# Self-attention tail of a Perceiver block: the division by the sums, the inverse roots and the order of the last stage

### What is the reference?

```python
x = x + cross_attention(layernorm(x), ctx, mask)          # 16 heads, 2048 keys, 2 rows of 128 tokens
# self-attention, 16 heads of 16, causal
qkv = (layernorm(x) @ w_qkv).reshape(B, S, 3, H, D)
q, k, v = qkv[:, :, 0], qkv[:, :, 1], qkv[:, :, 2]
q = q * rsqrt(sum(q * q, -1) + 1e-6);  k = the same        # then rope on the even heads
logits = where(causal, einsum('bshd,bthd->bhst', q, k) * q_gain, min)
y = einsum('bhst,bthd->bshd', softmax(logits), v).reshape(B, S, Dm)
x = x + y @ w_out
x = x + experts(layernorm(x))                              # 8 experts, top 2, gates from a router
```

### What was edited?

The probabilities of self-attention are no longer multiplied by the inverse sums. The inverse sums are written out over the 256 columns of y, transposed on TensorE (`R`), copied, and multiplied into the transposed y (`yT`, now on VectorE). The inverse roots of the unit norm are one `pow` on GpSimd (`root`); the three Newton steps go. For row 1 the sums of the exponentials are taken by VectorE (`Z`) and not by the exponential, the first two copies of transposed probabilities (`T0`, `T1`) are on VectorE, and `rope` goes from GpSimd to VectorE. The orders of the tail's lists are new.

```diff
         def pool_step(pool, name, b):
             if name == "x1":
+                norm_root(pool, 1, b)
                 pool.wait_ge(proj_added, G * (b + 1))
                 pool.memset(vz[b][:, :, :], 0.0)
                 pool.memset(qkz[b][:, :, :], 0.0).then_inc(s_("qkz_clear"), 1)
-                norm_root(pool, 1, b)
+            elif name == "root":
+                pool.wait_ge(s_("norm_sums"), b + 1)
+                pool.tensor_tensor(norm_s[b][:, 2, :], norm_s[b][:, 1, :], minus_half[:, 0:1].broadcast_to([P, 2 * SH]), ALU.pow)\
+                    .then_inc(s_("root_y"), 1)
...
             elif name == "qk":          # ScalarE
                 act.wait_ge(s_("qk_pe"), b + 1)
+                act.activation(sq[b][:, :], bank(B_BANK), ACT.Square).then_inc(s_("squares"), 1)
                 act.activation(qk_c[b][:, :], bank(B_BANK), ACT.Copy).then_inc(s_("qk_copied"), 1)
-                act.activation(sq[b][:, :], bank(B_BANK), ACT.Square).then_inc(s_("squares"), 1)
...
                 for n in range(4 * g, 4 * g + 4):          # ScalarE, S
-                    last = act.activation(sm1[b][:, n, :], sm1[b][:, n, :], ACT.Exp, bias=stat_s[:, b, 1, n:n + 1],
-                                          accum_out=stat_s[:, b, 2, n:n + 1])
+                    if b == 0:
+                        last = act.activation(sm1[b][:, n, :], sm1[b][:, n, :], ACT.Exp, bias=stat_s[:, b, 1, n:n + 1],
+                                              accum_out=stat_s[:, b, 2, n:n + 1])
+                    else:
+                        last = act.activation(sm1[b][:, n, :], sm1[b][:, n, :], ACT.Exp, bias=stat_s[:, b, 1, n:n + 1])
...
-            elif name == "yT":
-                act.wait_ge(s_("self_y"), 4 * b + 4)
-                act.activation(yT[b][:, :], bank(B_BANK, DC * P), ACT.Copy).then_inc(s_("yT_ready"), 1)
+            elif name == "R":
+                act.wait_ge(s_("inv_turned"), b + 1)
+                act.activation(rT[b][:, :], bank(R_BANK[b][0], DC * P), ACT.Copy).then_inc(s_("inv_copied"), 1)
...
-            elif name[0] == "N":        # VectorE
+            elif name[0] == "T":
+                g = int(name[1])
+                dve.wait_ge(s_("self_pT"), 4 * b + g + 1)
+                dve.tensor_copy(p1T[b][:, g % 2, :, :].rearrange("p r t -> p (r t)"), bank(T_BANK[b][g])).then_inc(s_("pT_copied"), 1)
+            elif name[0] == "Z":
                 g = int(name[1])
                 dve.wait_ge(s_("self_exp"), 4 * b + g + 1)
-                dve.reciprocal(stat_s[:, b, 3, 4 * g:4 * g + 4], stat_s[:, b, 2, 4 * g:4 * g + 4]).then_inc(s_("self_inv"), 1)
+                dve.tensor_reduce(stat_s[:, b, 2, 4 * g:4 * g + 4], sm1[b][:, 4 * g:4 * g + 4, :], AX.X, ALU.add).then_inc(s_("self_sum"), 1)
+            elif name == "R":
+
+                dve.wait_ge(s_("self_exp"), 4 * b + 4)
                 if b > 0:
-                    over_sum(dve, g, b)
+                    dve.wait_ge(s_("self_sum"), 4)
+                inv_v = inv_b[b][:, :].rearrange("p (c g odd d) -> p c g odd d", c=DC, g=4, odd=2)
+                sum_v = stat_s[:, b, 2, :].rearrange("p (g c odd) -> p g c odd", g=4, c=DC)
+                for c in range(DC):
+                    last = dve.reciprocal(inv_v[:, c], sum_v[:, :, c, :].unsqueeze(3).broadcast_to([P, 4, 2, SD]))
+                last.then_inc(s_("self_inv"), 1)
+            elif name == "yT":
+                dve.wait_ge(s_("inv_copied"), b + 1)
+                dve.wait_ge(s_("self_y"), 4 * b + 4)
+                dve.tensor_tensor(yT[b][:, :], bank(B_BANK, DC * P), rT[b][:, :], ALU.mult).then_inc(s_("yT_ready"), 1)
...
             elif name[0] == "T":        # TensorE
                 g = int(name[1])
-                pe.wait_ge(s_("norm_dve") if b else s_("norm_pool"), g + 1)
+                pe.wait_ge(s_("self_exp"), 4 * b + g + 1)
...
+            elif name == "R":
+                pe.wait_ge(s_("self_inv"), b + 1)
+                pe.wait_ge(s_("pT_copied"), 4 * b + R_BANK[b][1])
+                for c in range(DC):
+                    mm = pe.transpose(bank(R_BANK[b][0])[:, c * P:(c + 1) * P], inv_b[b][:, c * P:(c + 1) * P], ident[:, :])
+                mm.then_inc(s_("inv_turned"), 1)
...
-            run_tail(pool, pool_step, ("x1", "rope", "proj"))
+            run_tail(pool, pool_step, ("x1", "root", "proj"))
...
             run_tail(pe, pe_step, [
-                ("gu", 2), ("down", 0), "hT1", ("gu", 3), "qk", "v", ("down", 1), ("gu", 4), ("gu", 5), "qkTa",
-                "qkTb", ("down", 2), "S0", ("down", 3), "T0", ("gu", 6), "T1", "Y1", "T2", "T3", "Y3",
-                "proj", ("down", 4), ("gu", 7), "hT2", "router", ("down", 5), ("gu", 8), ("down", 6), ("gu", 9),
+                ("gu", 2), ("down", 0), "hT1", "qk", "v", ("gu", 3), ("down", 1), "qkTa", "qkTb", ("down", 2), "S0",
+                ("gu", 4), ("down", 3), "T0", "T1", ("gu", 5), "T2", "Y1", "T3", "R", "Y3",
+                "proj", ("gu", 6), ("down", 4), ("gu", 7), "hT2", "router", ("down", 5), ("gu", 8), ("down", 6), ("gu", 9),
...
             run_tail(act, act_step, [
-                ("tanh", 1), ("raw", 2), ("tanh", 2), "hT1", ("raw", 3), "qk", "v", ("raw", 4), "qkTa", "qkTb", ("tanh", 3), ("raw", 5),
-                ("tanh", 4), "S0", "S1", "S2", "S3", "T0", "T1", "T2", "T3", "yT", ("tanh", 5), ("raw", 6), "hT2",
+                ("tanh", 1), ("raw", 2), "hT1", ("tanh", 2), "qk", "v", ("raw", 3), "qkTa", "qkTb", ("tanh", 3),
+                "S0", "S1", "S2", "S3", ("raw", 4), "T2", "T3", "R", ("tanh", 4), ("raw", 5), ("tanh", 5), ("raw", 6), "hT2",
...
             run_tail(dve, dve_step, [
-                "stats1", ("glu", 1), "h1", ("clip", 2), ("bias", 0), ("glu", 2), ("clip", 3), ("add", 0),
-                "qk", "inv0", "inv1", "inv2", "unit", ("add", 1), ("clip", 4), ("glu", 3), "S0", "S1", "S2", "N0", "S3", "N1", "N2",
-                "N3", ("glu", 4), ("clip", 5), ("add", 2), ("add", 3), "proj", "stats2", ("glu", 5), "h2", ("clip", 6),
+                "stats1", ("bias", 0), "h1", ("glu", 1), ("clip", 2), ("add", 0), "qk", "rope", "unit", ("glu", 2), ("add", 1),
+                ("clip", 3), ("glu", 3), "S0", "S1", "S2", "S3", "T0", "Z0", "T1", "Z1", "Z2", "Z3", "R", ("clip", 4), ("add", 2),
+                ("add", 3), "yT", ("glu", 4), ("clip", 5), "proj", "stats2", ("glu", 5), "h2", ("clip", 6),
```

More of the change, by code:

```diff
@@ L15, in perceiver_block @@
                     gate_up, gate_up_bias, down, down_bias, rope, out):
-    f32, i32, f32r, bf16, u8 = mybir.dt.float32, mybir.dt.int32, mybir.dt.float32r, mybir.dt.bfloat16, mybir.dt.uint8
+    f32, f32r, bf16, u8 = mybir.dt.float32, mybir.dt.float32r, mybir.dt.bfloat16, mybir.dt.uint8
     ALU, ACT, AX = mybir.AluOpType, mybir.ActivationFunctionType, mybir.AxisListType
@@ L34, in perceiver_block @@
     LN_EPS, UNIT_EPS = 1e-5, 1e-6
-    ROOT_BITS = float(0x5F3759DF)
     ALPHA, LIMIT = 1.702, 7.0
@@ L182, in perceiver_block @@
         rot_b = per_row("rot_b", [SH, SD], f32, 1, 5120)
+        inv_b = per_row("inv_b", [D], f32, 1, 4096)
+        rT = per_row("rT", [DC * P], f32, 1, 5120)
         y1 = per_row("y1", [D], f32, 1, 6144)
@@ L301, in perceiver_block @@
         s_ = {name: sem(name) for name in (
-            "qk_copied", "rotated", "even_ready", "root_y", "norm_gain", "qkz_clear", "qk_final", "qk_pe",
+            "qk_copied", "rotated", "even_ready", "root_y", "norm_gain", "self_sum", "inv_turned", "inv_copied", "qkz_clear", "qk_final", "qk_pe",
             "squares", "v_pe", "v_ready", "self_nb", "self_exp", "self_pT", "self_y", "pT_copied",
             "yT_ready", "gap", "gap_exp", "gu_pe", "up_clip", "gate_min", "glu", "tanh_ready", "res_added",
-            "root_u", "att_sum", "x1_ready", "norm_a", "norm_sums", "self_scores", "self_max", "att_inv",
-            "x1_half", "self_inv",
-            "norm_pool", "norm_dve", "self_proj", "x2_ready", "router_ready", "lg", "top", "cmp", "before", "above",
+            "att_sum", "x1_ready", "norm_a", "norm_sums", "self_scores", "self_max", "att_inv",
+            "x1_half", "self_inv", "self_proj", "x2_ready", "router_ready", "lg", "top", "cmp", "before", "above",
             "ranked", "gap_one", "second", "gap_inv", "both", "gates_ready", "gatesT", "gatesT_copied",
@@ L324, in perceiver_block @@
         T_BANK = [(2, 2, 2, 2), (2, 4, 5, 2)]
+        R_BANK = [(2, 4), (4, 2)]
+        T_ON_DVE = [(), (0, 1)]
         S_SETS = [{0: (0, 1), 2: (2, 3)}, {0: (0, 1, 2, 3)}]
@@ L342, in perceiver_block @@
             ("x1", "dve", 0), ("x1b", "dve", 1), ("stats1", "dve", 2), ("h1", "dve", 4), ("hT1", "pe", 5), ("hT1", "act", 6),
-            ("qk", "pe", 7), ("qk", "act", 9), ("v", "pe", 8), ("v", "act", 10), ("qk", "dve", 10), ("inv0", "dve", 11),
-            ("inv1", "dve", 12), ("inv2", "dve", 13), ("qkTa", "pe", 16), ("qkTa", "act", 17), ("qkTb", "pe", 17),
+            ("qk", "pe", 7), ("qk", "act", 9), ("v", "pe", 8), ("v", "act", 10), ("qk", "dve", 10),
```

(8 more changed lines are left out.)

### What did one profiled run look like?

One profiled execution on the slowest core, in us unless ns is written; L12 is line 12 of the kernel. 1 busy time (PEld: TensorE's weight loads), 2 busy tenths in 40 slices (PEclk: granted clock), 3 DMA queues, 4 the chain that ended last, 5 costly groups with the idle time before them and its releaser, 6 DMA issues.

```text
span 381.7 us, 7077 instructions
## 1 busy us (share of the span) xinstructions
PE 360.5 (94%) x2436; PEld 317.2 (83%) x2436; DVE 275.1 (72%) x781; ACT 218.9 (57%) x479; POOL 56.9 (15%) x107
## 2 busy tenths in 40 slices
PE   1999989999999999999999999999999999868995
PEld 1877869989899889898988898888888997757994
DVE  3875457777877777777796887976587766794864
ACT  1526376656665566656655656786656654474542
POOL 2535011011010110101111230335000002200000
PEclk9999999999999999999999999999999999989999
DMA  6990620000000000000000000000000029000000
GB/s 217 346 322 2 220 86 0 2 0 3 0 0 0 0 0 0 0 2 1 3 0 2 1 2 1 2 0 3 2 0 3 0 61 357 27 1 2 1 15 14
DMA packets 12300, 16.15 MB, mean 42 GB/s; under 512 B 984, under 2 KB 7912, under 8 KB 12272
## 3 DMA queue, kind: packets, MB, share of 16 engines
q1 hardware_dynamic: 11360, 14.94, 11.7%
q10 hardware_dynamic: 912, 0.85, 0.7%
HBM read 15.53 MB, written 0.26 MB: 41 GB/s over the span
## 4 chain that ended last, share of the span: by engine, by line
PE 88%; DVE 5%; ACT 2%; DMA 2%; issue 1%; POOL 1%; DVEq 0%; POOLq 0%
PE ps L1002 14%; PE ps L982 8%; PE ps L1016 8%; PE ps L1017 8%; PE ps L1018 8%; PE ps L983 7%; PE ps L984 7%; PE ps L757 7%; PE ps L1027 4%; PE ps L923 4%; PE ps L773 3%; PE ps L959 2%; PE ps L931 2%; DMA xt<-in_x_dram 2%; PE ps L908 1%
## 5 line engine op out<-in xcount | busy, mean ns | idle before, releaser
L1201 DVE TENSOR_TENSOR pT_lo<-ps,pT_hi 128x512 fp32r<-128x512 f32 x128 | 88.4, 691 | 60.5 <-ACT pT_hi L1087 57.4
L1087 ACT ACTIVATE pT_hi<-ps 128x512 fp32r<-128x512 f32 x128 | 76.5, 597 | 96.0 <-PE ps L1002 90.9
L1016 PE MATMUL ps<-pT_hi,ctx_hi 128*128 128x256 f32 x256 | 82.4, 322 | 0.0
L1002 PE MATMUL ps<-ident,probs 128*128 128x128 f32 x512 | 76.7, 272 | 0.7 <-ACT probs L1097 0.7
L1002 PEld LDWEIGHTS ps<-ident,probs 128*128 128x128 f32 x512 | 63.2, 140 | 17.1 <-ACT probs L1097 0.8
L1207 DVE CUSTOM_DVE_ANT_0 scores<-ps,mask_bias,row_max 128x512 f32<-128x512 f32 x96 | 71.3, 743 | 5.0 <-PE ps L984 4.8
L1097 ACT ACTIVATE probs<-scores,neg_max 128x1024 f32<-128x1024 f32 x64 | 73.2, 1143 | 0.1
L1018 PE MATMUL ps<-pT_hi,ctx_lo 128*128 128x256 f32 x256 | 71.9, 281 | 0.0
L1017 PE MATMUL ps<-pT_lo,ctx_hi 128*128 128x256 f32 x256 | 71.8, 280 | 0.0
L982 PE MATMUL ps<-ctxT_hi,qs_hi 128*128 128x512 f32 x128 | 57.3, 447 | 1.7 <-DVE row_max L1207 1.7
L983 PE MATMUL ps<-ctxT_lo,qs_hi 128*128 128x512 f32 x128 | 50.5, 395 | 0.0
(11 more groups left out here) (158 smaller groups left out, 476.0 us busy)
## 6 DMA issues: line engine op xcount, KB each, us to landing
gu_b<-_L_ffn_gate_up_proj_dram SPq DMA_DIRECT2D x5, 512.0 KB, 7.0
wq_s<-in_L_xattn_Wq_dram SPq DMA_DIRECT2D x4, 512.0 KB, 7.7
wo_s<-in_L_xattn_Wo_dram SPq DMA_DIRECT2D x1, 2048.0 KB, 10.9
gu_a<-_L_ffn_gate_up_proj_dram SPq DMA_DIRECT2D x3, 512.0 KB, 4.6
down_b__105<-in_L_ffn_down_proj_dram SPq DMA_DIRECT2D x6, 256.0 KB, 5.6
ctx_s<-in_ctx_dram SPq DMA_DIRECT2D x2, 512.0 KB, 8.7
w_qkv_s<-in_L_attn_w_qkv_dram SPq DMA_DIRECT2D x1, 768.0 KB, 4.2
mask_u<-in_mask_BxS_bf_dram ACTq DMA_DIRECT2D x1, 512.0 KB, 6.0
```

Of the source, the lines that this page charges most:

```text
L1002: mm = pe.transpose(bank(4 + t % 2)[:, j * P:(j + 1) * P], probs[:, (a - d) % 2, h, kb * P:(kb + 1) * P], ident[:, :])
L1016: pe.matmul(u_bank, ch, hi, start=(kb == 0), stop=False)
L1087: act.activation(pT_hi[:, t % 4, :], bank(4 + t % 2), ACT.Copy).then_inc(hi_ready, 1)
L1201: dve.tensor_tensor(pT_lo[:, t % 4, :], bank(4 + t % 2), pT_hi[:, t % 4, :].bitcast(f32), ALU.subtract).then_inc(lo_ready, 1)
```

### How fast was the old version?

| | |
|---|---|
| median of 3 runs | 383.69 us (383.25 to 383.85) |
| the profiled execution, its own time | 383.53 us |
| its span in the profile | 381.7 us |
| TensorE (PE) busy | 360.5 us, 94% of the span |
| VectorE (DVE) busy | 275.1 us, 72% |
| ScalarE (ACT) busy | 218.9 us, 57% |
| GpSimd (POOL) busy | 56.9 us, 15% |
| chain that ended last | PE 88%, DVE 5%, ACT 2%, DMA 2%, issue 1%, POOL 1% |

### What was predicted before the run?

The kernel was taken as bound by TensorE, 94% busy. Less idle time 2.8 us plus clock 1.8 us minus new costs 0.7 us gave 3.9 us, so 379.8 us, between 378.0 and 382.2.

### What happened to the run time?

New time over old: 1.013, so slower.

| | before | changed |
|---|---|---|
| median | 383.47 us (4 runs) | 389.19 us (4 runs) |
| ratio, 95% interval | 1 | 1.013 (1.0105 to 1.0155) |
| the profiled execution, its own time | 383.53 us | 388.59 us |
| its span | 381.7 us | 386.8 us |
| mean granted clock of TensorE | 0.995 | 0.986 |

The kernel is 1.3% slower.

A forecast was written before the change was run, and what follows sets the result against it.

The forecast's parts named there:

- The step that failed: Row 1's unit norm: Newton steps, 2.5 us from the first to the scaling, become one GpSimd operation of perhaps 1 us.
- What hung on it: Row 1's self-attention: with q and k computed ahead of an expert product, scores should start about 3 us earlier.
- New waits ahead of them: Ahead of row 1's scores: q and k wait for hT1, transposes for the unit norm; 0.5 us more than before.
- The clock: Two windows of row 1's tail at clocks 0.94 and 0.87 lose 1.8 us, won back if short waits keep it up.
- The strongest way to the other side: VectorE's row 1 queue releases Y and proj late, TensorE waits as before, clock falls twice: 385.5 us; slower at all: 0.06.
- Its largest piece: Largest idle piece of TensorE between row 1's scores and proj: about 1 us, before the transposed inverse sums.
- The rest of the sum: Row 1, scores to proj: idle falls from 5.3 to about 2.5 us; two extra transposes cost 0.2 us.

### Why was the prediction wrong?

The main cause: one GpSimd power over 128x32 elements takes 5.53 us, and it stands on the path from the sums of squares to the scaled q and k, where TensorE's list has too little other work. In the changed kernel TensorE waited 4.19 us there, against 0.76 us before. With a multiplication of the same operands put in its place, and the lists and waits as they were, that operation took 0.34 us, the wait 0.35 us, and the kernel 380.39 us in place of 388.59 us. With the power alone put into the kernel before (and rope on VectorE, as in the change), that kernel went from 383.51 to 387.47 us. With the Newton steps back in the changed kernel it took 384.10 us, no longer apart from before (ratio 1.0025, 0.9998 to 1.0051).

How much of the loss is the power's is less sharp than these medians, because the three changed executions also had lower mean clocks (0.982 to 0.991) than most others. At a mean clock of 0.991 the change cost 2.6 us (386.87 us against 384.26 us, the median of six executions of the kernel before).

The profile before had one row of this operation, the same power over a single column (GpSimd's timeline; start us, us, instruction):

```profile
318.30 0.55 POOL L294 TENSOR_TENSOR ln_rs<-ln_ve,minus_half 128x1 f32<-128x1 f32 x1
```

Point by point:

- **The step that failed** is the price of the power, "one GpSimd operation of perhaps 1 us, beside rope on VectorE": it measured 5.53 us. It was a guess with no row under it. The one row above, over a single column, says nothing of the price per column. With 5.53 us for 32 columns, the difference is 4.98 / 31 = 0.16 us for each further column, if each costs the same. From the added epsilon to the first operation that reads the roots, the path became 2.7 us longer (5.83 against 3.13 us) where about 1.5 us less was forecast. Rope on VectorE was over 1.2 us after the power began, so VectorE then waited 4.41 us for the roots.
- **What hung on it** failed too. The scores were to start about 3 us earlier than before, with q and k ahead of an expert product; they started 3.7 us later (335.11 us against 331.39 us in the chains). New waits ahead of them were to cost 0.5 us more than before. They cost 0.57 us for the copy of layer norm's output, 0.6 us more for that output itself, and 4.19 - 0.76 = 3.4 us more for q and k.
- **The clock** was forecast to stay up and give 1.8 us back. It cost more instead. Against the kernel with the multiplication, stretches with the same products took longer in the changed kernel: 4.34 against 2.66 us from the q and k products to the next expert product, 4.23 against 2.98 us from the transposes of q and k to the next one, 4.43 against 2.84 us from the output projection to the down product, together 4.5 us. With the 3.84 us of the wait this makes 8.4 us, less the 0.3 us by which the tail began earlier: 8.05 us, where the two profiled executions lie 8.07 us apart. The middle fall follows the power's wait, so 3.84 + 1.25 = 5.1 us are tied to the power. The first fall lies ahead of the power and the last one some 17 us behind its end. They fell behind waits (1.21 and 0.57 us; 1.65 and 0.62 us) that the kernels with the multiplication and with Newton steps have too, without a fall: why the clock fell there in this execution and not in those is open. Against the kernel before, TensorE's waits from the output of layer norm to the projection grew from 6.6 us to 1.21 + 0.57 + 4.19 + 0.42 + 1.65 + 0.62 = 8.7 us. That is 2.0 us of the 5.1 us between the two profiled executions; most of the rest is products at the lower clock, in three places and not one.
- **The strongest way to the other side** was named as VectorE's queue of sums, copies, rope and inverses holding back y and the projection as long as before. That did not happen: from the scores to the projection TensorE waited 0.42 + 1.65 + 0.62 = 2.7 us, against 3.35 + 0.69 + 0.74 + 0.51 = 5.3 us before. Its largest piece, before the transposed inverse sums, is 1.65 us where about 1 us was forecast; the two reciprocals over 128x128 elements ahead of it take 0.9 us each. That wait is also in the kernel that took 380.39 us, so its length is no cause of the loss.
- **The rest of the sum nearly held.** Without the multiplications by the inverse sums, and with products placed under the exponentials, the 3.35 us wait went to 0.42 us. With the power's length taken away the kernel took 380.39 us, 3.1 us under before, with the clock up throughout, where 379.8 us was forecast with a power of 1 us. A power of 1 us would have cost no more than the multiplication there: it would have ended at 325.39 us, and VectorE was busy with rope until its next operation at 325.45 us. That kernel computes no roots, so it is a bound and no version to use.
- **With real roots the rest gives nothing yet**: 384.10 us, and 383.40 us with GpSimd's two memsets ahead of the root of layer norm again, against 383.51 us before. The new order takes two expert products from in front of the transposes of q and k, and with the Newton steps TensorE waits 2.70 us there, against 0.76 us before. The inverses add 1.64 us. TensorE's waits from the output of layer norm to the projection add up to 0.58 + 0.76 + 3.35 + 0.69 + 0.74 + 0.51 = 6.6 us before, and to 1.21 + 0.56 + 2.70 + 0.42 + 1.64 + 0.62 = 7.2 us with the new order and the Newton steps: the waits moved and did not shrink.

### What carries over to other kernels?

Fewer instructions on a path are not less time on it. Look for the row of the same operation on the same engine; if the only row is of another width, carry as a rival the case that its time grows with the width. When work is moved in order to fill one wait, the place it was taken from is the next one to price. Where TensorE's clock can fall, a wait costs its own length and sometimes a fall behind it, so compare executions at equal granted clock, or at least say how far their clocks lie apart.

### What did the runs show of the hardware?

- The GpSimd power took 5.53 us over 128x32 elements (5.45 us for row 0) and 0.55 us over 128x1, a multiplication of the same operands 0.34 us. The span is real time: VectorE's next operation began at 330.67 us, behind the power's end at 330.63 us.
- VectorE's `TENSOR_SCALAR` on 128x256 elements was held up beside two memsets of GpSimd: it took 1.26 us instead of 0.41 us and ended at 319.42 us, 0.15 us after the second memset, while the memsets took 0.53 and 0.74 us as elsewhere. The Trainium skill (SBUF — State Buffer, "Who interferes with whom") says that `tensor_scalar` can run in a mode that takes a pair of ports shared with GpSimd, and that then the one that issued first holds them for its whole instruction while the other is blocked. This case's trace agrees for the first memset, which began 0.09 us before VectorE's operation. The second one began 0.37 us after VectorE's operation and was not held either, which that rule does not tell; and behind a block up to its end at 319.27 us, VectorE's 0.41 us would have ended at 319.68 us and not at 319.42 us. In the kernel before, a `BATCH_NORM_STATS2` beside the same memsets took 0.43 us, as it did with no memset beside it, and a `SCALAR_TENSOR_TENSOR` of 128x256 elements beside the second one took 0.42 us, as elsewhere.
- Small operations of VectorE (128x32 elements) beside GpSimd's rope took 0.37 to 0.60 us in four cases of five, with the Newton steps put back, and 0.19 us after it. GpSimd's power did not hold VectorE up: rope beside it took 0.42, 0.33, 0.28 and 0.43 us, the same as with the multiplication.
- Executions of one kernel differ in steps of about 0.0045 in the mean granted clock, and in the profiled ones the step is one fall of the clock: none at 1.000, one at 0.996, two at 0.991, three at 0.986. With the Newton steps put back: 382.78 us at 1.000, 384.01 us at 0.996, 385.69 us at 0.991, 386.75 us at 0.987; the kernel before: 382.36 us at 1.000, 383.44 us at 0.996, 384.31 us at 0.991.
- At an equal clock a wait cost about its own length. The power alone, 2.7 us of added wait: 386.30 us against 383.44 us (median of eleven at 0.995 and 0.996), 2.9 us, and 387.48 us against 384.26 us at 0.991, 3.2 us. The Newton steps in place of the multiplication, 2.35 us of added wait: 382.80 us against 380.39 us, all at 1.000, 2.4 us. The memsets ahead of the root, 0.63 us less of wait: 0.6 us less at 0.996, 0.9 us less at 1.000.
- The Trainium skill (TensorE: Matmul & The Clock Gate, "What's actually happening") says that the clock is set by how busy the engine has been recently, judged over a window that runs freely and does not start anew with the kernel. That fits what is seen here: the same waits of 1.21 and 0.57 us were followed by a clock of 0.66 in one kernel's execution and 1.00 in another's. No run here shows the window itself, and it is not shown that this is why they differ.
